# Splitting the bend of a four-headed attention layer between GpSimd and ScalarE

### What is the reference?

```python
q = jnp.einsum('bnd,hdo->bhno', x, Wq) + bq[None, :, None, :]
k = jnp.einsum('bnd,hdo->bhno', x, Wk) + bk[None, :, None, :]
scores = jnp.einsum('bhno,bhmo->bhnm', q, k) / dk
scores = jax.nn.leaky_relu(scores, 0.2)
mask = -10000000000.0 * (1.0 - edge_index.astype(scores.dtype))
scores = scores + mask[:, None, :, :]
prop = jax.nn.softmax(scores, axis=-1)
feats = jnp.einsum('bhnm,bhmo->bhno', prop, v)
out = jnp.mean(feats, axis=1)
```

### Which lines change?

GpSimd bends columns 0 to 383 of each tile in three operations (add the bias and clip at zero; scale by 4 and add the bias; add the scores), in place; ScalarE's Prelu covers columns 384 to 2048, the last being the least value. The exponential waits for both. GpSimd's bend of a tile comes after its minimum and after whatever else GpSimd does in that step.

```diff
+BY_POOL = 384
...
+        steep = sb("steep", [P, BY_POOL])
...
+            def bend_part(n):
+
+                if n >= r.steps:
+                    return
+                cols = r.slot(n)[:, 0:BY_POOL]
+                pool.wait_ge(prep_own[ATTEND], min(n // GROUP + 1, G))
+                if n > 0:
+                    pool.wait_ge(s.leaky_pool, n)
+                bias = head_bias[:, n % T, r.head(n):r.head(n) + 1]
+                pool.tensor_scalar(steep[:], cols, bias, 0.0, ALU.add, ALU.min).then_inc(s.biased_pool, 1)
+                pool.wait_ge(s.biased_pool, 2 * n + 1)
+                pool.tensor_scalar(steep[:], steep[:], 1.0 / GAT_SLOPE - 1.0, bias, ALU.mult, ALU.add).then_inc(s.biased_pool, 1)
+                pool.wait_ge(s.biased_pool, 2 * n + 2)
+                pool.tensor_tensor(cols, cols, steep[:], ALU.add).then_inc(s.leaky_pool, 1)
...
             if r.heads:
                 for n in range(AHEAD[ATTEND]):
                     least(n)
+                    bend_part(n)
             for n in range(r.steps):
                 if r.heads:
                     least(n + AHEAD[ATTEND])
...
+                if r.heads:
+                    bend_part(n + AHEAD[ATTEND])
                 for g, f in beside(layer, n):
                     finish_pool(pool, layer, g, f)
...
-                    both = r.slot_and_lowest(n)
+                    both = r.slot_and_lowest(n)[:, BY_POOL:]
                     act.activation(both, both, ACT.Prelu, bias=head_bias[:, n % T, r.head(n):r.head(n) + 1],
                                    alpha=1.0 / GAT_SLOPE).then_inc(s.leaky, 1)
...
                 act.wait_ge(*((s.leaky, n + 1) if heads else (s.masked, n + 1)))
+                if heads:
+                    act.wait_ge(s.leaky_pool, n + 1)
```

More of the change, by code:

```diff
@@ L830, in __init__ @@
                 self.masked = sem(f"r{layer}_masked")
-                self.least = sem(f"r{layer}_least")
                 self.leaky = sem(f"r{layer}_leaky")
@@ L834, in __init__ @@
                 self.turned = sem(f"r{layer}_turned")
-                self.blocked = sem(f"r{layer}_blocked")
+                if layer == ATTEND:
+                    self.blocked = sem("blocked")
+                    self.least = sem("least")
+                    self.biased_pool = sem("biased_pool")
+                    self.leaky_pool = sem("leaky_pool")
                 self.evac_dve = sem(f"r{layer}_evac_dve")
```

### What did one profiled run look like?

How to read it: one execution, slowest core, us unless ns; L and a number is a source line. 1 busy time by engine, 2 the same in 40 slices (tenths; PEclk the granted TensorE clock), 3 DMA queues, 4 the chain that set the end, 5 groups by cost and what they waited for, 6 DMA issues and landing times. The chain is left out here.

```text
span 611.9 us, 10222 instructions; the slowest of 8 cores (608.0 to 611.9 us)
## 1 busy us (share of the span) xinstructions
PE 545.4 (89%) x3720; PEld 346.3 (57%) x3720; DVE 534.5 (87%) x858; ACT 549.8 (90%) x571; POOL 139.5 (23%) x285
## 2 busy tenths in 40 slices
PE   5398788878899889999999999999998888799995
PEld 4376566643437657676666666666665664233332
DVE  0899898789868999999999999999999753899994
ACT  4799996698977999999999999999999827999994
POOL 6200000000000234444343543443331310000000
PEclk9599999979899889999999999999999998799999
DMA  7999000000000288888888878888787800000001
GB/s 145 90 86 87 5 1 2 2 1 1 1 1 1 46 207 214 204 205 210 215 192 208 213 188 208 218 195 200 201 203 184 213 20 2 0 2 1 0 2 34
DMA packets 27106, 64.36 MB, mean 105 GB/s; under 512 B 10416, under 2 KB 10544, under 8 KB 27056
## 3 DMA queue, kind: packets, MB, share of 16 engines
q1 hardware_dynamic: 20560, 45.02, 29.6%
q0 software_dynamic: 6272, 18.42, 18.0%
q10 hardware_dynamic: 224, 0.27, 0.2%
HBM read 18.85 MB, written 0.52 MB: 32 GB/s over the span
## 5 line engine op out<-in xcount | busy, mean ns | idle before, releaser
L1089 PE MATMUL ps<-feat_high,query 128*128 128x512 f32 x256 | 110.5, 431 | 7.0 <-DVE lowest L1388 6.7
L1286 ACT ACTIVATE probs<-probs 128x2048 f32<-128x2048 f32 x57 | 114.4, 2007 | 1.5
L1388 DVE CUSTOM_DVE_ANT_0 probs<-ps,mask 128x1024 f32<-128x1024 f32 x96 | 112.3, 1204 | 1.1 <-PE ps L1090 1.1
L1149 PE MATMUL ps<-turned,node_buf 128*64 128x256 f32 x880 | 107.5, 385 | 2.2 <-DMA turned<-probs_t 1.6
L1090 PE MATMUL ps<-feat_low,query 128*128 128x512 f32 x256 | 102.6, 401 | 0.0
L1418 DVE STREAM_TRANSPOSE probs_t<-probs 128x1792 f32<-128x1792 f32 x47 | 96.0, 2042 | 4.9 <-ACT probs L1286 3.5
L1271 ACT ACTIVATE probs<-probs,head_bias 128x2049 f32<-128x2049 f32 x48 | 95.9, 1997 | 0.7 <-POOL probs L1032 0.7
L1149 PEld LDWEIGHTS ps<-turned,node_buf 128*64 128x64 f32 x880 | 58.7, 136 | 34.3 <-issue 8.0
L1089 PEld LDWEIGHTS ps<-feat_high,query 128*128 128x128 f32 x256 | 48.6, 190 | 45.4 <-DVE lowest L1388 19.4
L1113 PE MATMUL ps<-ident,probs 128*128 128x128 f32 x254 | 40.1, 285 | 17.8 <-ACT probs L1286 17.4
L1574 PE MATMUL ps<-probs_t,v_norm 128*64 128x512 f32 x192 | 49.2, 639 | 6.1 <-DVE v_norm L1684 6.1
(11 more groups left out here) (202 smaller groups left out, 1026.7 us busy)
## 6 DMA issues: line engine op xcount, KB each, us to landing
turned<-probs_t SPq DMA_DIRECT2D x264, 112.0 KB, 2.8
third<-probs_t SPq DMA_DIRECT2D x108, 112.0 KB, 2.8
turned<-probs_t POOLq DMA_DIRECT2D x88, 112.0 KB, 3.5
mask<-in_adj POOLq DMA_DIRECT2D x16, 256.0 KB, 29.7
third<-probs_t POOLq DMA_DIRECT2D x36, 112.0 KB, 3.6
feats<-in_x_turned SPq DMA_DIRECT2D x1, 512.0 KB, 4.9
node_buf<-in_x SPq DMA_DIRECT2D x1, 512.0 KB, 5.4
out<-third SPq DMA_DIRECT2D x4, 128.0 KB, 2.1
```

What stands on the lines that cost most here:

```text
L1089: pe.matmul(ps[:, cols], own, feat_high[:, cols], start=True, stop=False)
L1149: mm = pe.matmul(into[half:half + D], nodes[layer][:, j, :], columns, start=(j < 2), stop=(j >= T - 2))
L1286: act.activation(r.slot(n), r.slot(n), ACT.Exp, scale=-1.0, bias=r.lowest_of(n), accum_out=denom[:, t:t + 1]).then_inc(s.probs, 1)
L1388: dve.tensor_tensor_reduce(r.slot(n)[:, cols], ps[:, S0 + hf * HALF:S0 + (hf + 1) * HALF], mask[:, t, cols], GROW * GAT_SLOPE, HIGHEST, AL ...
```

### How long did it take before?

| what | value |
|---|---|
| time, median of 3 runs | 613.68 us (612.41 to 614.2) |
| the profiled execution's own time | 613.75 us |
| its span on the slowest core | 611.9 us (cores 608.0 to 611.9) |
| PE busy | 545.4 us (89%) |
| VectorE (DVE) busy | 534.5 us (87%) |
| ScalarE (ACT) busy | 549.8 us (90%) |
| GpSimd (POOL) busy | 139.5 us (23%) |
| granted TensorE clock, mean of each core | 0.964 to 0.986 of full speed |

### What did the forecast say?

ScalarE was taken to set the pace at 4.5 us a tile, VectorE close behind; then GpSimd at 9.4 + 8.4 = 17.8 us per four tiles. From 4.50 to about 4.46 over 62 tiles saves 2 us: 611.5 us, 80% between 605 and 625.

### Faster or slower?

Run time went up by 6.5%.

The changed kernel takes 653.35 us (median of 4 runs, 652.66 to 654.67) beside 613.48 us for the kernel before: a ratio of 1.065, 95% interval 1.063 to 1.068. It is 40 us slower, outside the predicted range. All medians here are of executions in which no die ran at a lower granted clock; the one that did, 650.33 us with GpSimd's bend left out and one die at 0.88 to 0.90, is left aside.

A forecast was written before the change was run, and what follows sets the result against it.

The forecast's parts named there:

- The two tensor_scalars should cost 0.55 to 0.65 each: GpSimd's first two bend operations at 384 columns: 0.55 to 0.65 us each, from a 284 ns fixed part and a 602 ns cast.
- The arithmetic of GpSimd's rate: GpSimd in the four-headed layer: bend 9.4 us plus present work 8.4 make 17.8 us in four tiles, 4.45 a tile.
- the older work with its gaps: What GpSimd already does in the four-headed layer: 7.9 us busy in four tiles, or 8.4 with gaps.
- The strongest way to the other side: Tensor_scalars take 0.75 us each, GpSimd needs 4.7 us a tile, late minima hold ScalarE and VectorE: about 625 us; slower 0.37.
- what ScalarE's shorter bend is worth: In the four-headed layer, ScalarE saves some 0.36 us a tile, VectorE holds 4.37 to 4.4: at most about 7 us gained.
- The third operation's price: GpSimd's tensor_tensor adding the scores: about 1.0 us at 384 columns, from 735 ns at 256 and 1281 at 512.
- GpSimd's bend of a tile would be ready in time for the exponential: The bend's latency is covered: a tile's exponential comes about one and a half steps after its bias work.

### Why was the prediction wrong?

**The cause.** The change hands 384 of 2048 columns of each of 64 tiles to GpSimd in three operations. The first, a tensor_scalar that adds the bias and takes the minimum with zero, takes 1597 ns. With it GpSimd needs 5.17 us a tile, in a layer that took 4.52, and sets its pace: it is busy 47.6 of 50 us, the layer grows from 284.6 to 325.5 us, and the kernel from 613.5 to 653.4. With this operation and its neighbour replaced by forms that take 584 and 594 ns, and the columns, waits and order kept (the clip at zero left out), the kernel took 611.31 us beside 612.93 for the kernel before. With both operations slow (1584 and 1572 ns) it took 720.25 us, a single run. While GpSimd is full, the layer follows its work microsecond for microsecond: 0.99 us more a tile made each tile 0.99 us longer.

**The step that failed: "The two tensor_scalars should cost 0.55 to 0.65 each".** These are the first two of GpSimd's three operations, and the figures are microseconds. The second did cost that, at 586 ns. The first took 1597, 2.5 times the upper end. The price had been put together from a one-column minimum (284 ns) for the fixed part and a 512-column cast (602 ns) for the columns. Neither row is a two-operation tensor_scalar over many columns, and no such row existed in the trace of before. The price depends on the pair: add with multiply in either order took 0.58 to 0.59 us, and add-min, add-add, min-add and multiply-min 1.57 to 1.61. Each of the two places took about 0.58 us in some kernels and about 1.6 in others, by its pair. With 192 columns the first operation took 962 ns, so it is the rate by column that differs: 3.3 ns, where the multiply-add has 0.8. The Trainium skill says in the page GPSIMD Engine Reference, section Engine selection, that one-input operations on GpSimd are "roughly line-rate". The trace agrees for the multiply-add pair, at 0.8 ns a column, and not for add-min, at 3.3: the measurement decides.

**The arithmetic of GpSimd's rate held.** The forecast was 17.8 us of GpSimd in four tiles, 4.45 a tile. One more microsecond in one operation makes about 5.4; measured were 5.17, as the older work with its gaps came to a little less than the 8.4 us in four tiles that I had put. With the two tensor_scalars at 584 and 594 ns, as I had put them, the time was 611.31 us, where the forecast was 611.5. How close these two are is in part luck: the forecast had GpSimd at 4.45 us a tile set the pace or share it, but with GpSimd's bend left out altogether the kernel took 612.76 us, so another engine held the layer there, near the same length.

**The strongest way to the other side was named and mis-sized.** The prediction's case for a slower kernel was this mechanism, with 0.75 us for each tensor_scalar, 4.7 us a tile and 625 us. The sum of the two was 2.18 us, not 1.5, and the time 653. The range ended at 625 too, though no row of the kernel before bounded the price at 0.75 us.

**The second mis-sized term: what ScalarE's shorter bend is worth.** The forecast let VectorE hold the step at 4.37 to 4.4 us, and at most about 7 us be gained. The bend did shrink nearly as forecast, from 1996 to 1675 ns (0.32 us, forecast 0.36). With it alone, GpSimd's part and its wait left out, the kernel took 612.76 us beside 613.18 (ratio 0.9974 to 1.0001), and the layer went from 4.52 to 4.48 us a tile. I had multiplied the step by VectorE's busy share as though VectorE could reach 100%, and passed over TensorE, busy 49.92 and 49.95 of 50 us in the same two stretches of the kernel before. With the bend shortened alone, TensorE's matmuls make up about 92% of the chain of waits through the layer on the slowest core, so TensorE is the engine that holds the step there by this profile. TensorE and VectorE hand each other the single set of score banks, and short waits between them stay: 4.2 us in 180 of TensorE's weight loads for VectorE, 1.9 of VectorE for TensorE. What relieving TensorE would bring was not tried.

**What held besides.** The third operation's price, about 1.0 us by the forecast, measured 0.96 to 1.01. That GpSimd's bend of a tile would be ready in time for the exponential, if only its rate sufficed, held too: with both tensor_scalars at 0.58 to 0.59 us the exponential waited 10.4 us in 160 for GpSimd, and the kernel was no slower for it. The older GpSimd operations, VectorE's (1204 ns the mask, 2044 the transpose) and the granted clock stayed at their values.

### What carries over to other kernels?

Before work moves to an idle engine, look for a row of the same operation, in the same form and at several hundred columns, on that engine. If there is none, the price is open by a factor, and the range must say so; on GpSimd the choice of the two arithmetic operations of one tensor_scalar alone changed it 2.7 times, from 586 to 1597 ns. An engine that is not full has room for (step minus its present work) per tile and no more: here GpSimd, busy 21 to 23 us of 50, had about 2.5 us a tile, and the three operations took 3.2. And before anything is moved off the busiest engine, check all the others in the same window: where a second one is nearly full, it can take most of the relief away. Here TensorE stood at 99.9%, and 0.32 us a tile taken from ScalarE made the layer 0.035 us a tile shorter.

### What did the runs show of the hardware that was not expected?

- A GpSimd tensor_scalar of 128x384 float32 with one scalar from a column and one immediate took 581 to 594 ns as (add, multiply) or (multiply, add), and 1572 to 1607 ns as (add, min), (add, add), (min, add) or (multiply, min). The immediate's value made no difference to (add, min), 1597 ns with 0.0 and 1584 with 4.0. Both prices were seen in place and into another tensor, though no pair was run both ways. At 192 columns the add-min form took 962 ns and the multiply-add form 431. Why adding twice is slower than multiply-add the runs don't tell.
- These durations hardly varied: the 48 first operations of the changed kernel on three of the four slots lay between 1582 and 1606 ns, while VectorE and ScalarE worked beside them. That speaks against a contention with them for memory as the cause, which no run tested by itself.
- GpSimd's tensor_tensor took 959 ns on three of the four slots and 1008 on the fourth at 384 columns, and 575 and 593 at 192, so 2.0 to 2.2 ns a column; the 735 ns at 256 columns lie close to that line.
